# Router scores of the dense-expert stages on four column strips, turned back by one transpose

## The chip, the cores and the metric

The kernel runs on one core of a Trainium2 chip. The metric is the time on the device in microseconds of one execution. Three executions of the kernel before were timed.

## The reference

Two layers of a transformer act on x, 2 x 2048 tokens of 256 features in f32. The order is: a mixture of 32 experts, gated linear attention, the same mixture again, then a mixture of 8 experts, a mixing layer with a scan over time, and the mixture of 8 experts again. Each acts on a layer norm of x and is added to x. The change touches the mixture of 8 experts only, which stands in the kernel twice:

```python
expert_scores = x_flat @ router_w.T            # 4096 x 8, f32
top_scores, selected = jax.lax.top_k(expert_scores, 2)
top_scores = jax.nn.softmax(top_scores)
...
x1 = ragged_dot(xb, w1b, gs); x3 = ragged_dot(xb, w3b, gs)     # bf16
h = silu(x1) * x3
routed = ragged_dot(h, w2b, gs)
out = sum over the two experts of routed * top_scores
```

## The kernel before, in words

**Stages.** x stays in SBUF for the whole kernel, 32 tiles of 128 tokens. The stages follow one another: ffn0a, attn0 (project, attend), ffn0b, ffn1a, attn1, ffn1b. The last three are about 370 us of the span. ffn1a and ffn1b are the dense-expert stages: instead of sorting tokens they put every token through all 8 experts (512 hidden features in 4 tiles of 128) and multiply the hidden features by the token's gate, which is zero for the 6 experts that were not chosen.

**Blocks and rounds.** A stage works on 8 blocks of 512 tokens (BT = 4 tiles). The function staged runs a software pipeline of five steps: in one round the block j2 gets its statistics on VectorE (DVE), j1 is normalized on ScalarE (ACT), transposed and scored on TensorE (PE), j0 gets its gates on DVE, je goes through the up-projection and jy through the down-projection. Each engine has its own program, written out in the function work of that engine; engines wait for each other by semaphores only. The order of PE in one round is: wait for raw_kept, turn the gates of je (gates, ps_g), turn the scores of j0 (turn_scores, line 2271), up-projection m = 1 and spread 0, down-projection half 0, up 2 and spread 1, transpose x of j1 (pe_turn, line 276), up 3 and spread 2, down half 1, **scores of j1 (pe_score, line 2022)**, spread 3, up m = 0 of the next block. "Spread" (line 2299) copies the turned gates over the partitions of the hidden features.

**The router.** pe_score makes the raw scores transposed: the router's weights (256 features in two halves k, by 8 experts) are the stationary operand, the normalized block (128 features by 512 tokens) moves, and 8 partitions of ps_r by 512 tokens come out. act_keep_raw (line 2011) copies them to raw_t in SBUF. turn_scores (line 2271) turns them, 8 x 128 at a time, into 128 tokens by 8, four times. keep_logits (line 2214) copies the result to logits, on which DVE finds the two best (gates, 0 to 10: max, index, one-hot, weights, sum, and a split into two bf16 parts, line 2148). The gates of a block are then turned on PE in the next round.

**Around them.** In ffn1a, DVE also has the combine of the expert sums of ffn0b (lines 1351 to 1362): for each block two halves of 1 MB come in by DMA from SP's queue (line 1327) as soon as the half buffer is free. The first block of ffn1b is transposed and scored at the tail of attn1 already (dense.pe_turn, dense.pe_score). ExpertWeights.load brings the weights in during the attention stage; DenseFirst holds the router's buffers. In attend, GpSimd (POOL) starts with three memsets of 128x512. At line 1902 of that stage there are matmuls of a kind with those of the change: four heads, each with its own 32 columns of weights and its own 128 moving columns, into four groups of 32 partitions:

```python
for n in range(P // DV):
    h = k * (P // DV) + n
    ins = mm(ps_o[n * DV:(n + 1) * DV, k, s, :],
             v_row[:, p, s, h * DV:(h + 1) * DV], att[:, p, s, h, :],
             start=False, stop=True, skip_group_check=True)
```

Of the kernel before, what the change touches and what calls it, by code (L numbers as in the profile page):

```python
# [12 lines left out]
ACT = mybir.ActivationFunctionType  # L13
AX = mybir.AxisListType

P = 128
D = 256
KD = D // P
# [4 lines left out]
BT = 4  # L23
BN = BT * P
# [6 lines left out]
C_IDENT = 0  # L31
# [47 lines left out]
def after(eng, sem, count):  # L79

    if not isinstance(count, int) or count > 0:
        eng.wait_ge(sem, count)


def number(b):

    return b, b % 2, b // 2
# [1555 lines left out]
class ExpertWeights:  # L1643


    def __init__(self, nc, sc, con, w, lent):
        self.nc, self.con, self.w = nc, con, w
        self.lent = lent
        self.wr = sc.sb("router1", [P, KD, E1])
        self.w1 = sc.sb("w1", [P, KD, H1], BF16)  # L1650
        self.w3 = sc.sb("w3", [P, KD, H1], BF16)
        self.w2 = sc.sb("w2", [P, NM1, D], BF16)
        self.landed = sc.sem("expert_weights_landed")
# [4 lines left out]

    def load(self):
        w, start = self.w, self.nc.sync.dma_start  # L1660
        start(self.wr[:], w["router1T"].rearrange("(k p) n -> p k n", p=P)).then_inc(self.landed, 16)
        for n, key in enumerate(("w1", "w3")):
            start(self.raw[n].rearrange("p (k n) -> p k n", k=KD),
                  w[key].rearrange("(k p) e f -> p k (e f)", p=P)).then_inc(self.landed, 16)
        start(self.raw[2].rearrange("p (m d) -> p m d", m=NM1),
              w["w2"].rearrange("(m p) d -> p m d", p=P)).then_inc(self.landed, 16)
# [19 lines left out]
def attend(nc, name, x, con, w, qd, kn, kd, v, gT, decay, spare, ew, ahead):  # L1686


    with Scope(nc, name) as sc:
# [45 lines left out]
        with nc.Block() as block:  # L1735
# [12 lines left out]
            @block.gpsimd  # L1748
            def _(pool):
                g = nc.gpsimd  # L1750

                def stage(c, p):
                    after(pool, a_made, c - 1)
                    for n in range(2):
                        ins = g.tensor_tensor(q_even[:, p, :, n, :], at(qd, c),
                                        con[:, C_EVEN + n:C_EVEN + n + 1].unsqueeze(2).to_broadcast([P, 2, P]),
                                        ALU.mult)
                    ins.then_inc(staged, 1)

                def step(j, ahead, behind):  # L1760
                    c, p, i = j
                    if isinstance(c, int) and c == NCH:
                        return
                    if ahead:
                        stage(c + 1, 1 - p)
                        pool.wait_ge(s_added, c + 1)
                        pool.wait_ge(o_made, c + 1)
                        g.tensor_tensor(state_m[:], state[:], heads[:].unsqueeze(1).to_broadcast([P, 2, D]),  # L1768
                                        ALU.mult).then_inc(s_masked, 1)

                g.memset(ahead.zero, 0.0).then_inc(ahead.zero_set, 1)
                g.memset(state[:], 0.0).then_inc(zeroed, 1)
                g.memset(state_m[:], 0.0).then_inc(zeroed, 1)
                pool.wait_ge(zeroed, 2)
                pool.wait_ge(constants_made, 1)
                stage(0, 0)
                steps(pool, step)
# [168 lines left out]
E1 = 8  # L1946
# [20 lines left out]
class DenseFirst:  # L1967


    def __init__(self, nc, sc, name, x, con, ew, ps_t, ps_r, ln=None):  # L1970
        self.nc, self.x, self.wr, self.ps_t, self.ps_r = nc, x, ew.wr, ps_t, ps_r
        self.ln = ln or NormWithShift(sc, nc, x, con, BT, ps_t)
        if ln:
            ln.place(sc, ps_t)
        self.xb = sc.sb(name + "_xb", [P, 2, KD, BN], BF16)
        self.raw_t = sc.sb(name + "_raw_t", [E1, BN])
        self.raw_made = sc.sem(name + "_raw_made")
        self.raw_kept = sc.sem(name + "_raw_kept")
        self.xb_made = sc.sem(name + "_xb_made")
        self.b_made = sc.sem(name + "_b_made")  # L1980
        self.logits_made = sc.sem(name + "_logits_made")
        self.logits_kept = sc.sem(name + "_logits_kept")
# [24 lines left out]
    def act_keep_raw(self, j):  # L2007
        (b, p, i), act = j, self.nc.scalar
        act.wait_ge(self.raw_made, b + 1)
        after(act, self.logits_made, b)  # L2010
        act.activation(self.raw_t[:], self.ps_r[0:E1, :], ACT.Copy).then_inc(self.raw_kept, 1)

    def pe_turn(self, j):
        after(self.nc.tensor, self.xb_made, j[0])
# [2 lines left out]
    def pe_score(self, j):  # L2017
        (b, p, i), pe = j, self.nc.tensor
        pe.wait_ge(self.ln.xT_ready, b + 1)
        after(pe, self.logits_kept, b)  # L2020
        for k in range(KD):
            ins = pe.matmul(self.ps_r[0:E1, :], self.wr[:, k, :], self.ln.xT[:, p, k, :],  # L2022
                            start=k == 0, stop=k == KD - 1)
        ins.then_inc(self.raw_made, 1)


def ffn1(nc, name, x, con, ew, first, ps_a, opened, combine=None, x_out=None, load_next=None, following=None):
# [7 lines left out]
    with Scope(nc, name) as sc:  # L2035
        ps_t, ps_r = first.ps_t, first.ps_r
# [4 lines left out]
        ln, xb, raw_t = first.ln, first.xb, first.raw_t  # L2041
# [3 lines left out]
        logits = sc.sb("logits", [P, 2, BT, E1])  # L2045
# [26 lines left out]
        with nc.Block() as block:  # L2072
# [133 lines left out]
            @block.scalar  # L2206
            def _(act):
                opened.wait(act)
                s = nc.scalar

                def keep_logits(j):
                    b, p, i = j
                    act.wait_ge(logits_made, b + 1)
                    s.activation(logits[:, p], ps_r[:, 0:BT * E1].rearrange("p (t e) -> p t e", e=E1),
                                 ACT.Copy).then_inc(logits_kept, 1)

                def keep_ab(j, m):
                    c = NM1 * j[0] + m
                    act.wait_ge(a_made, c + 1)
                    after(act, prod_made, c + 1 - NM1)  # L2220
                    s.activation(silu[:, m], ps_a[:], ACT.Silu).then_inc(a_kept, 1)  # L2221
                    act.wait_ge(b_made, c + 1)
                    s.activation(b16[:, m], ps_b[:], ACT.Copy).then_inc(ab_kept, 1)  # L2223

                def work(j2, j1, j0, je, jy):
                    for m in range(NM1):
                        if je:
                            keep_ab(je, m)
                        if m == 0:
                            if j0:  # L2230
                                keep_logits(j0)
                            if je:
                                act.wait_ge(g_turned, je[0] + 1)
                                after(act, c_made, NM1 * je[0])
                                s.activation(gate_t[:], ps_g[:, 0:BN], ACT.Copy).then_inc(g_kept, 1)
                        if m < 2 and j1:
                            first.act_apply(j1, m)
                        if m == 1 and following and je and not j0:
                            following.act_normed(number(0))
                        if m == 2 and following and je and not j0:  # L2240
                            following.ln.act(number(0))
                        if m == 2:
                            if j0:
                                act.wait_ge(diff_made, j0[0] + 1)
                                after(act, g_step, G_STEPS * (j0[0] - 1) + 8)
                                s.activation(part[:, 0, :], diff[:], ACT.Tanh, scale=-0.5)
                                s.activation(part[:, 1, :], diff[:], ACT.Tanh, scale=0.5).then_inc(part_made, 1)
                            if j1:
                                first.act_turned(j1)
                    if j1:  # L2250
                        first.act_turned16(j1)
                        first.act_keep_raw(j1)
                    if following and je and not j0:
                        following.act_first()

                if combine:
                    first.act_turned(number(0))
                    first.act_turned16(number(0))
                    ew.cast_constants()
                    first.act_keep_raw(number(0))  # L2260
                staged(act, work, NB)

            @block.tensor
            def _(pe):
# [2 lines left out]

                def turn_scores(j):
                    b, p, i = j
                    for t in range(BT):  # L2270
                        ins = nc.tensor.transpose(ps_r[:, t * E1:(t + 1) * E1], raw_t[:, t * P:(t + 1) * P],  # L2271
                                                  con[0:E1, C_IDENT:C_IDENT + E1])
                    ins.then_inc(logits_made, 1)

                def gates(j):
                    b, p, i = j
# [582 lines left out]
```

## Time and profile before

| | us |
|---|---|
| median of 3 runs | 1130.85 |
| the runs | 1120.89, 1130.85, 1130.95 |
| span of the profiled execution | 1123.8 |
| PE busy | 1007.6 (90%) |
| DVE busy | 723.7 (64%) |
| ACT busy | 555.9 (49%) |
| POOL busy | 381.1 (34%) |
| stage ffn1a, with the start of its first block | about 746 to 858 |
| stage attn1, to the start of ffn1b | about 858 to 1022 |
| stage ffn1b | about 1022 to 1124 |

The profile is of one execution; it gives the span from its first to its last instruction and no time of its own beside that. Busy time of an engine is the union of its instructions. Matmul records overlap, since each is shown with its whole latency, so the distance from one start to the next tells more than the lengths. An f32 matmul stands as two records; a bf16 matmul or an f32 transpose as one.

### The profile page before, as it was taken

Reading aid. Unit: us, or ns where it says so; the run is one execution under the profiler, and the core shown is the slowest. Engines: PE = TensorE matmul, PEld = TensorE weight load, DVE = VectorE, ACT = ScalarE, POOL = GpSimd, SP = SyncE. Lnnn points to the kernel's source line nnn. Section 1 sums busy time; section 2 is a strip of 40 time slices with the busy share of each in tenths; the row PEclk is TensorE's granted clock in tenths of the full one; section 3 lists DMA queues with packets and bytes.
Section 4 is the critical chain, followed back from the end, with each engine's and each line's share of the span. In section 5 each row is a group of like instructions: output and inputs, shape, how many; then the busy total and the mean of one; then the engine's idle time right before and its main releaser. Section 6 shows DMA issues by size and latency. Waiting matters only on the chain. (4 is left out here: it accounts for less than half of the span.)

```text
span 1123.8 us, 17056 instructions
## 1 busy us (share of the span) xinstructions
PE 1007.6 (90%) x5096; PEld 601.3 (54%) x5096; DVE 723.7 (64%) x2533; ACT 555.9 (49%) x1066; POOL 381.1 (34%) x451
## 2 busy tenths in 40 slices
PE   7999799969999899998999998957888799995997
PEld 4756566545555466665756665532334456652343
DVE  4588333147885476666598422158887799974885
ACT  6621233325665654547712333226667655544884
POOL 3005777810000233224006787611111256531110
PEclk9999899989999699999999999977889999996999
DMA  9849988854440902004246888756420000000012
GB/s 323 330 161 312 165 225 203 152 167 150 150 150 0 346 6 89 37 38 158 91 157 116 179 207 196 141 178 204 145 75 1 1 0 0 1 1 0 24 53 75
DMA packets 79655, 140.71 MB, mean 125 GB/s; under 512 B 16304, under 2 KB 47392, under 8 KB 77472
## 3 DMA queue, kind: packets, MB, share of 16 engines
q1 hardware_dynamic: 64224, 117.57, 30.3%
q0 software_dynamic: 15360, 22.29, 13.3%
q8 instruction: 32, 0.52, 0.2%
q14 instruction: 39, 0.32, 0.1%
HBM read 82.17 MB, written 58.72 MB: 125 GB/s over the span
## 5 line engine op out<-in xcount | busy, mean ns | idle before, releaser
L737 POOL DMA_INDIRECT ffn_sums<-ffn0a_xT,ffn0a_into x40 | 62.7, 1567 | 18.8 <-issue 9.2
L737 POOL DMA_INDIRECT ffn_sums<-ffn0b_xT,ffn0b_into x40 | 62.6, 1564 | 14.5 <-issue 9.2
L2716 PE MATMUL main_ps_k<-mixing_first_xk,mixing_wk 128*128 128x512 f32 (+1 forms) x96 | 46.6, 609 | 4.2 <-POOL main_opened_mark L1961 4.2
L1768 POOL TENSOR_TENSOR attn_attend_state_m<-attn_attend_state,attn_attend_heads 128x512 f32<-128x512 f32 x15 | 19.1, 1273 | 87.2 <-DVE attn_attend_state L1810 81.6
L1193 DVE TENSOR_TENSOR ffn0b_h<-ffn0b_sg,ffn0b_ps_b 128x160 f32<-128x160 f32 x32 | 10.3, 321 | 55.7 <-ACT ffn0b_sg L1028 55.6
L2721 PE MATMUL attn_ps_r<-mixing_first_xr,mixing_wr 128*128 128x512 f32 (+1 forms) x96 | 45.1, 592 | 0.0
L1193 DVE TENSOR_TENSOR ffn0a_h<-ffn0a_sg,ffn0a_ps_b 128x160 f32<-128x160 f32 x32 | 10.3, 321 | 53.8 <-ACT ffn0a_sg L1028 53.7
L866 PE MATMUL ffn0b_ps_b<-ffn0b_early,main_x 128*128 128x160 f32 x256 | 42.2, 309 | 2.7 <-DMA main_x<-w_experts 2.3
L888 PE MATMUL ffn0b_ps_b<-main_x,ffn0b_h 128*32 128x256 f32 (+2 forms) x144 | 44.2, 408 | 0.0
L2290 PE MATMUL main_ps_k<-dense_first_xb,main_w 128*128 128x512 bf16 x128 | 41.7, 410 | 2.2 <-ACT ffn1a_silu L2221 1.0
L888 PE MATMUL ffn0a_ps_b<-main_x,ffn0a_h 128*32 128x256 f32 (+2 forms) x144 | 43.5, 403 | 0.0
L2731 PE MATMUL attn_ps_y<-mixing_wv,attn_out 128*128 128x256 f32 (+1 forms) x192 | 43.0, 379 | 0.0
L1789 DVE COPY_PREDICATED main_spare<-attn_attend_causal,attn_attend_ps_a 128x1024 f32<-128x1024 int32 x32 | 40.0, 1302 | 4.6 <-issue 3.0
L866 PE MATMUL ffn0a_ps_b<-ffn0a_early,main_x 128*128 128x160 f32 x256 | 41.6, 306 | 0.6 <-DMA main_x<-w_experts 0.6
L866 PEld LDWEIGHTS ffn0b_ps_b<-ffn0b_early,main_x 128*128 128x128 f32 x256 | 37.3, 193 | 8.2 <-DMA main_x<-w_experts 3.6
L2731 PEld LDWEIGHTS attn_ps_y<-mixing_wv,attn_out 128*128 128x128 f32 (+1 forms) x192 | 36.4, 190 | 8.9 <-issue 3.3
L866 PEld LDWEIGHTS ffn0a_ps_b<-ffn0a_early,main_x 128*128 128x128 f32 x256 | 36.9, 191 | 6.1 <-issue 4.2
L2022 PE MATMUL main_ps_k<-dense_ln_xT,main_router 128*8 128x512 f32 x64 | 35.1, 677 | 3.5 <-ACT dense_ln_xT L1999 3.5
L1351 DVE TENSOR_TENSOR main_spare<-main_spare 128x1024 f32<-128x1024 f32 x28 | 34.1, 1217 | 6.0 <-POOL main_opened_mark L1961 5.9
L2592 DVE TENSOR_TENSOR_SCAN attn_st<-mixing_keep,mixing_first_carry,attn_kr 128x512 f32<-128x512 f32 (+1 forms) x24 | 31.9, 1329 | 8.5 <-ACT attn_kr L2666 8.5
L256 POOL TENSOR_TENSOR attn_head_ln_ve<-attn_head_ln_moments,attn_head_ln_eps 128x4 f32<-128x4 f32 x8 | 2.1, 268 | 103.8 <-DVE attn_head_ln_moments L232 103.8
L1810 DVE SCALAR_TENSOR_TENSOR attn_attend_state<-attn_attend_state,attn_decay,attn_attend_ps_s 128x256 f32<-128x256 f32 x32 | 13.9, 477 | 33.2 <-PE attn_attend_ps_s L1908 33.2
(497 smaller groups left out, 2691.5 us busy)
## 6 DMA issues: line engine op xcount, KB each, us to landing
main_spare<-ffn_sums SPq DMA_DIRECT2D x28, 1024.0 KB, 5.4
main_x<-w_experts SPq DMA_DIRECT2D x16, 1536.0 KB, 7.3
ffn_sums<-main_lent SPq DMA_DIRECT2D x36, 512.0 KB, 5.9
ffn_sums<-main_x SPq DMA_DIRECT2D x28, 512.0 KB, 3.9
ffn_rows<-ffn0a_early SPq DMA_DIRECT2D x8, 512.0 KB, 9.7
main_spare<-ffn_sums SPq DMA_DIRECT2D x8, 512.0 KB, 4.6
ffn_rows<-ffn0b_early SPq DMA_DIRECT2D x8, 512.0 KB, 2.8
x_out<-main_x SPq DMA_DIRECT2D x8, 512.0 KB, 2.9
```

The source lines that it names most:

```text
L737: g.indirect_dma_start(out=sums[:, :], out_offset=IndirectOffsetOnAxis(ap=into[:, at, j:j + 1], axis=0), in_=ys[:, n % NY, :], in_offset=N ...
L866: ins = mm(ps_b[:, p, j * CAP:(j + 1) * CAP], we[:, r, n, j, k * F:(k + 1) * F], xgT[:, k, e // ME % 2, e % ME].rearrange("p a b -> p (a b)"),
L888: ins = mm(ps_b[row:row + m, 2 + piece % 2, 0:D], eh[:, p, at:at + m], we[:, r, n, 2, :], start=True, stop=True)
L1193: v.tensor_tensor(eh[:, p, :], esg[:, p, :], ps_b[:, p, CAP:2 * CAP], ALU.mult).then_inc(eh_made, 1)
L1351: v.tensor_tensor(parts[:, half, 0:2], parts[:, half, 0:2], parts[:, half, 2:4], ALU.add)\
L1789: vec.copy_predicated(att[:, p, s].rearrange("p (r n) i -> p r n i", n=2), causal[:].unsqueeze(1).unsqueeze(1).to_broadcast([P, 4, 2, P]), ...
L2022: ins = pe.matmul(self.ps_r[0:E1, :], self.wr[:, k, :], self.ln.xT[:, p, k, :], start=k == 0, stop=k == KD - 1)
L2290: ins = mm(ps[:], wt[:, k, m * P:(m + 1) * P], xb[:, p, k, :], start=k == 0, stop=k == KD - 1)
L2592: v.tensor_tensor_scan(st[0:rows, m % 2], keep[0:rows, m:m + 1].to_broadcast([rows, BN]), kr[0:rows, m % 2], carry[0:rows, p, m:m + 1], AL ...
L2716: ins = mm(ps_k[0:rows, m % 2], wk[:, k, at:at + rows], xk[:, p, k, :], start=k == 0, stop=k == KD - 1)
L2721: ins = mm(ps_r[0:rows, m % 2], wr[:, k, at:at + rows], xr[:, p, k, :], start=k == 0, stop=k == KD - 1)
L2731: ins = mm(ps_y[:, t, :], out[0:rows, p, m, t * P:(t + 1) * P], wv[0:rows, m, :], start=m == 0, stop=m == NMH - 1)
```

## The change

The eight weight columns of the router are padded with zeros to 32, in a buffer that GpSimd sets to zero before the DMA fills the first eight. Each of the four tiles of 128 tokens gets its own matmul and its own 32 columns of the array: tile t writes the partitions 32 t to 32 t + 31 of ps_r, in columns 0 to 127. Where two matmuls of 512 moving columns stood there are eight of 128. The raw scores are then a square of 128 x 128 (strip t, expert) by (token), kept by one ACT instruction of 128 columns and turned by one transpose of 128x128. keep_logits reads the first 8 of each 32 columns.

```diff
--- before.py
+++ after.py
@@ -1646,7 +1646,7 @@
     def __init__(self, nc, sc, con, w, lent):
         self.nc, self.con, self.w = nc, con, w
         self.lent = lent
-        self.wr = sc.sb("router1", [P, KD, E1])
+        self.wr = sc.sb("router1", [P, KD, P // BT])
         self.w1 = sc.sb("w1", [P, KD, H1], BF16)
         self.w3 = sc.sb("w3", [P, KD, H1], BF16)
         self.w2 = sc.sb("w2", [P, NM1, D], BF16)
@@ -1658,7 +1658,7 @@
 
     def load(self):
         w, start = self.w, self.nc.sync.dma_start
-        start(self.wr[:], w["router1T"].rearrange("(k p) n -> p k n", p=P)).then_inc(self.landed, 16)
+        start(self.wr[:, :, 0:E1], w["router1T"].rearrange("(k p) n -> p k n", p=P)).then_inc(self.landed, 16)
         for n, key in enumerate(("w1", "w3")):
             start(self.raw[n].rearrange("p (k n) -> p k n", k=KD),
                   w[key].rearrange("(k p) e f -> p k (e f)", p=P)).then_inc(self.landed, 16)
@@ -1768,6 +1768,7 @@
                         g.tensor_tensor(state_m[:], state[:], heads[:].unsqueeze(1).to_broadcast([P, 2, D]),
                                         ALU.mult).then_inc(s_masked, 1)
 
+                g.memset(ew.wr[:], 0.0)
                 g.memset(ahead.zero, 0.0).then_inc(ahead.zero_set, 1)
                 g.memset(state[:], 0.0).then_inc(zeroed, 1)
                 g.memset(state_m[:], 0.0).then_inc(zeroed, 1)
@@ -1973,7 +1974,7 @@
         if ln:
             ln.place(sc, ps_t)
         self.xb = sc.sb(name + "_xb", [P, 2, KD, BN], BF16)
-        self.raw_t = sc.sb(name + "_raw_t", [E1, BN])
+        self.raw_t = sc.sb(name + "_raw_t", [P, P])
         self.raw_made = sc.sem(name + "_raw_made")
         self.raw_kept = sc.sem(name + "_raw_kept")
         self.xb_made = sc.sem(name + "_xb_made")
@@ -2008,7 +2009,7 @@
         (b, p, i), act = j, self.nc.scalar
         act.wait_ge(self.raw_made, b + 1)
         after(act, self.logits_made, b)
-        act.activation(self.raw_t[:], self.ps_r[0:E1, :], ACT.Copy).then_inc(self.raw_kept, 1)
+        act.activation(self.raw_t[:], self.ps_r[:, 0:P], ACT.Copy).then_inc(self.raw_kept, 1)
 
     def pe_turn(self, j):
         after(self.nc.tensor, self.xb_made, j[0])
@@ -2018,9 +2019,12 @@
         (b, p, i), pe = j, self.nc.tensor
         pe.wait_ge(self.ln.xT_ready, b + 1)
         after(pe, self.logits_kept, b)
+        strip = P // BT
         for k in range(KD):
-            ins = pe.matmul(self.ps_r[0:E1, :], self.wr[:, k, :], self.ln.xT[:, p, k, :],
-                            start=k == 0, stop=k == KD - 1)
+            for t in range(BT):
+                ins = pe.matmul(self.ps_r[t * strip:(t + 1) * strip, 0:P], self.wr[:, k, :],
+                                self.ln.xT[:, p, k, t * P:(t + 1) * P], start=k == 0, stop=k == KD - 1,
+                                skip_group_check=True)
         ins.then_inc(self.raw_made, 1)
 
 
@@ -2211,7 +2215,7 @@
                 def keep_logits(j):
                     b, p, i = j
                     act.wait_ge(logits_made, b + 1)
-                    s.activation(logits[:, p], ps_r[:, 0:BT * E1].rearrange("p (t e) -> p t e", e=E1),
+                    s.activation(logits[:, p], ps_r[:, 0:P].rearrange("p (t e) -> p t e", t=BT)[:, :, 0:E1],
                                  ACT.Copy).then_inc(logits_kept, 1)
 
                 def keep_ab(j, m):
@@ -2267,10 +2271,7 @@
 
                 def turn_scores(j):
                     b, p, i = j
-                    for t in range(BT):
-                        ins = nc.tensor.transpose(ps_r[:, t * E1:(t + 1) * E1], raw_t[:, t * P:(t + 1) * P],
-                                                  con[0:E1, C_IDENT:C_IDENT + E1])
-                    ins.then_inc(logits_made, 1)
+                    nc.tensor.transpose(ps_r[:, 0:P], raw_t[:], con[:, C_IDENT:C_IDENT + P]).then_inc(logits_made, 1)
 
                 def gates(j):
                     b, p, i = j
```

## Rows read from the trace of the kernel before

**Rows 1.** The page: first line.

```profile
span 1123.8 us, 17056 instructions
```

**Rows 2.** Windows table: us, PE, PEld, DVE, ACT, POOL busy, granted clock, DMA.

```profile
809.90:824.35 14.45, 12.01 (x56) 5.26 (x57) 12.96 (x50) 9.51 (x19) 1.65 (x4) 0.88 0.45 144
824.35:840.30 15.95, 13.57 (x57) 5.64 (x57) 13.17 (x50) 9.56 (x19) 1.73 (x5) 0.79 0.05 20
...
1033.60:1044.10 10.50, 8.74 (x41) 3.28 (x40) 7.61 (x41) 10.01 (x21) 1.23 (x3) 1.00 0.00 0
...
1077.40:1088.40 11.00, 10.69 (x56) 4.62 (x57) 9.25 (x44) 9.37 (x20) 1.71 (x4) 1.00 0.14 48
```

**Rows 3.** By source: matmul records of lines 2022 and 2271, min/median/max ns.

```profile
L2022 PE MATMUL main_ps_k<-dense_ln_xT,main_router x64: 592/592/1061, 749.9 to 1097.3; 128*8 128x512 f32 x64
...
L2271 PE MATMUL main_ps_k<-main_con,dense_first_raw_t x64: 198/202/272, 754.1 to 1099.7; 8*128 8x8 f32 x64
```

**Rows 4.** Timeline of PE, one round of ffn1b: start, length, work, idle before.

```profile
1084.98 1.88 PE L2022 MATMUL main_ps_k<-dense_ln_xT,main_router 128*8 128x512 f32 x4
...
1087.55 0.59 PE L2290 MATMUL ffn1b_ps_b<-dense_first_xb,main_w 128*128 128x512 bf16 x2
1088.43 0.38 PE L2280 MATMUL ffn1b_ps_g<-main_ident,ffn1b_split 128*16 128x128 bf16 x4 [0.28 <-issue]
```

**Rows 5.** Timeline of DVE and ACT, same round.

```profile
1084.71 1.40 DVE L227 BATCH_NORM_STATS2 dense_ln_stats<-main_x 128x6 f32 x4
...
1088.15 0.18 DVE L2148 TENSOR_TENSOR ffn1b_split<-ffn1b_gate,ffn1b_split 128x32 bf16<-128x32 f32 x1
...
1089.19 0.20 ACT L2214 ACTIVATE ffn1b_logits<-main_ps_k 128x32 f32<-128x32 f32 x1 [0.35 <-PE main_ps_k L2271]
```

**Rows 6.** Timeline of PE in the attention stage: column strips of 32.

```profile
443.02 0.32 PE L1902 MATMUL attn_attend_ps_o<-main_spare,attn_attend_v_row 128*32 128x128 f32 x4
...
443.02 0.43 PE L1902 MATMUL attn_attend_ps_o<-main_spare,attn_attend_v_row 128*32 128x128 f32 x8
443.38 0.49 PE L1898 MATMUL attn_attend_ps_o<-attn_attend_q_all,attn_attend_state_m 128*128 128x128 f32 x2
```

**Rows 7.** Groups by line and shape: full 128 by 128 transposes.

```profile
L276 PE MATMUL main_ps_t<-main_con,mixing_ln_xn 128*128 128x128 f32 x64 | 8.4, 274 | 0.6 <-ACT mixing_ln_xn L2498 0.6
```

**Rows 8.** Timeline of PE and DVE, start of ffn1a.

```profile
749.87 3.45 PE L2022 MATMUL main_ps_k<-dense_ln_xT,main_router 128*8 128x512 f32 x4 [1.17 <-ACT dense_ln_xT L1999]
...
759.88 3.57 PE L2022 MATMUL main_ps_k<-dense_ln_xT,main_router 128*8 128x512 f32 x4 [1.17 <-ACT dense_ln_xT L1999]
...
755.72 1.21 DVE L1351 TENSOR_TENSOR main_spare<-main_spare 128x1024 f32<-128x1024 f32 x1
```

**Rows 9.** SP's queue and the DMA view, start of ffn1a (last column: us to landing).

```profile
748.75 2.29 SPq L1327 DMA_DIRECT2D main_spare<-ffn_sums  x2
...
main_spare<-ffn_sums SPq DMA_DIRECT2D x4, 1024.0 KB, 5.5
```

**Rows 10.** Timeline of PE and DVE, start of ffn1b.

```profile
1028.90 3.58 PE L2022 MATMUL main_ps_k<-dense_ln_xT,main_router 128*8 128x512 f32 x4 [1.11 <-ACT dense_ln_xT L1999]
1032.41 0.86 PE L2290 MATMUL main_ps_k<-dense_first_xb,main_w 128*128 128x512 bf16 x2
...
1028.59 0.19 DVE L2148 TENSOR_TENSOR ffn1b_split<-ffn1b_gate,ffn1b_split 128x32 bf16<-128x32 f32 x1
```

**Rows 11.** Timeline of PE and DVE, round before the last scores are turned.

```profile
1099.13 0.39 PE L2280 MATMUL ffn1b_ps_g<-main_ident,ffn1b_split 128*16 128x128 bf16 x4
...
1097.59 0.18 DVE L2148 TENSOR_TENSOR ffn1b_split<-ffn1b_gate,ffn1b_split 128x32 bf16<-128x32 f32 x1
```

**Rows 12.** Timeline of PE, tail of attn1.

```profile
1006.64 1.88 PE L2022 MATMUL main_ps_k<-dense_ln_xT,main_router 128*8 128x512 f32 x4
```

**Rows 13.** Timeline of PE, ffn1a after its longest idle time.

```profile
778.52 0.59 PE L2280 MATMUL ffn1a_ps_g<-main_ident,ffn1a_split 128*16 128x128 bf16 x4 [3.41 <-DVE ffn1a_split L2148]
```

**Rows 14.** Timeline of POOL, start of the attention stage.

```profile
371.40 2.33 POOL L1755 TENSOR_TENSOR attn_attend_q_even<-attn_qd,main_con 128x256 f32<-128x256 f32 x4 [3.18 <-DVE attn_attend_heads L1824]
```

## The prediction

> **What bounds the kernel now.** I began with the page for the span [rows 1], then cut both dense-expert stages into rounds (one block of 512 tokens each) with the windows table, and last followed single rounds in the timeline, because an engine's share of the span says nothing about a wait that alternates between four engines. What the reader is to see: in ffn1a a round takes 14.45 to 15.95 us and DVE is busy for 13 of them; in ffn1b it takes 11.0 us, PE is busy for 10.69 and DVE for 9.25 [rows 2]. PE looks like the bound of ffn1b, and the scores are 1.88 us of its round [rows 4]. But the timeline shows a second chain that arrives just later. In the round that ends at 1088.43 PE has finished the last up-projection at 1088.14 and then stands idle for 0.28 us before it turns the gates [rows 4]. What it waits for is the gate split on DVE, begun at 1088.15 and done at 1088.33 [rows 5]. DVE gets there from the block statistics at 1084.71 without a gap that the scores could close: those start before the scores of that round do (1084.98), and read x alone. So the loop of a full round is: gates turned on PE, scores turned, logits kept on ACT, apply and the SiLUs on ACT, x turned on PE, up-projection, hidden product on DVE, statistics, gates, and back. **The score matmuls are not on it**; the four small transposes of the scores (line 2271) are, since ACT takes the logits (1089.19) right behind them [rows 5]. In ffn1a the same holds with more room: PE is idle for up to 3.41 us before the gates are turned, waiting for the split of DVE, which has the combine to do as well [rows 13].
>
> **The change part by part.** The sum is made against the profiled execution, whose span is 1123.8 us; no time of its own is given beside that span. The three runs (1120.89, 1130.85, 1130.95) lie on both sides of it, so that span and median differ by 7.05 us, 0.6%, for reasons that are no part of the change. I take differences from the trace and put them on the median. A measurement of this kernel can tell about 1% (11.3 us) from no change.
>
> Scores. Before: two matmuls of 128x512 f32 in four records, 1.88 us with the clock at its 2.4 GHz level [rows 4], and 3.45 to 3.58 us at 1.2 GHz, where the stages start [rows 8, 10]. After: eight matmuls of 128x128 on four strips of 32 columns, sixteen records. The trace has the very shape at line 1902, four heads with weights of 128x32, 128 moving columns, f32. Of its eight records four begin together and are over 0.32 us later, all eight take 0.43 us, and the next full matmul starts 0.36 us after the first [rows 6]. Two such groups make 0.72 us. The ends: if the second group only adds two further waves of 0.11 us (0.43 less 0.32), it is 0.65 us; if nothing overlaps, 1.88 us as now, or a little more for the loads of weights. I take 0.72, the shape being the same: **1.16 us saved per block**, and twice 0.72 against 3.58, so 2.1 us, at the low clock. The weights are padded with zeros, which changes neither columns nor records.
>
> The step in and out of strips lies inside that 0.36 us. The Trainium skill, "TensorEngine Tiling (Array Packing)", Key Properties, says that a change of tiling mode drains the engine, which speaks against a change that adds such steps between full-array matmuls. The page states no time for it. Since the group at line 1902 stands between full-array matmuls, the row has the drain in it; by the rule alone the gain would only be smaller than 1.16 us by an unknown amount.
>
> Where does 1.16 us count? Sixteen blocks have scores. Eleven of them lie under the DVE chain, and there PE only waits longer (0.28 us becomes about 1.4 us). Five places remain:
> - The tail of attn1, where PE is saturated and block 0 of ffn1b is scored [rows 12]: 1.16 us, for the output matmuls behind it start earlier and the stage ends with them.
> - The start of ffn1a. Block 0's scores take 3.45 us and 2.1 us of it go [rows 8]. DVE could then begin the first half of block 2's combine earlier than 755.72. That data was asked for at 748.75 and lands a median of 5.5 us later, at 754.25 [rows 8, 9], so the DMA is late next and 1.47 us at most are won. I take 1.4. Block 1's scores (759.88) lie beside this DVE work.
> - The start of ffn1b. The split of DVE is done at 1028.78, and PE runs alone from the scores at 1028.90 on [rows 10]: 2.1 us go. The up-projection at 1032.41 had 0.86 us because the clock rose in it [rows 10]; moved forward it falls wholly under the low clock, for which I take back 0.5. That leaves 1.6 us.
> - The last scored round of ffn1b. PE turns the gates at 1099.13 with no idle time before, and DVE's split was over at 1097.77 [rows 11]. The slack of 1.36 us is more than 1.16, so all 1.16 us count. The last such round of ffn1a has the same pattern (one row stands for the two): 1.16 us.
> Together 3 x 1.16 + 1.4 + 1.6 = 6.5 us.
>
> Turning the scores back. Four transposes of 8x8 (0.20 us a record [rows 3]) in a row become one of 128x128, of which such a record takes 0.27 us [rows 7]. From the gates' transposes (1088.43) to the logits (1089.19) 0.76 us pass now [rows 4, 5], 0.38 of them for the gates. I estimate 0.1 us saved in each of 12 rounds, 1.2 us; the ends are 0.15 us each and, if the load of 128 columns of weights comes late, a loss of 0.05.
>
> Keeping the raw scores on ACT shrinks from 512 to 128 columns and stays beside other work in full rounds. The logits are read with a stride, the same 32 numbers: nothing. The new memset of 128x64 on POOL comes ahead of three of 128x512 and is covered by the 3.18 us for which POOL then waits for DVE's constants [rows 14]; uncovered, it would be a fraction of a microsecond, once. The queue of SP gains nothing and loses nothing, as the router's DMA is the same bytes. No wait is added.
>
> Sum: 6.5 + 1.2 = **7.7 us**, span 1116.1, on the median 1123.2 us.
>
> **The rivals.**
> 1. The clock takes some of it back in ffn1a. PE's idle time there grows by 1.2 us a round. Already now low stretches follow it: the gates' transposes after 3.41 us idle take 0.59 us against 0.38 [rows 13, 4]. A round with granted clock 0.79 lasts 15.95 us, one with 0.88 lasts 14.45 [rows 2], so a longer low stretch is worth about 1.5 us. Three rounds of it leave 3.2 us: 1127.7. For it: the two rounds differ by chance of phase more than by idle time. Against: if the clock falls earlier in a longer idle time, part of the low stretch is spent idle.
> 2. Slower. In ffn1b the idle time before the gates, now 0.28 us, becomes 1.4 us, and the clock starts to fall there too. It decides if the clock falls at least once in six full rounds of ffn1b and four of ffn1a: ten times 1.5 us is 15, less 7.7 is a loss of 7.3 us: 1138.2. Against: the round 1033.60 to 1044.10 has PE idle for 1.8 of 10.5 us and keeps clock 1.00 [rows 2]. Nothing in the rows shows strips in particular holding it down, for line 1902 lies between full matmuls. Under about five falls it is not slower.
> 3. PE is the bound after all, and every block wins its score time: 16 x 1.16 + 2 x 0.9 for the two at the low clock, with 1.2 for the transposes, 21.6 us: 1109.3. The chain of waits would have to pass through PE wherever the idle time is 0.28 us. Against it is the split's end at 1088.33, 0.10 us before the gates.
> 4. The strips do not run together, or PE waits for the loads of weights: 16 records in a row take 1.9 us or more, and only the transposes win: 1129.7. Against: [rows 6].
>
> **How the numbers follow.** Forecast 0.50, rival 1 0.20, rival 2 0.09, rival 3 0.13, rival 4 0.08. The forecast's own range, with its bounds (1.23 and 1.0 us a score, 0.35 to 1.47 at the start of ffn1a, transposes) and one clock stretch more or less, is 1120 to 1127; the runs before differ by 10 us among themselves without any change, and the median of a few can fall on either side, which widens it to 1113. To leave out no more than 2 in 10 I take 1110 to 1132, which holds about half of rival 3. Faster by over 1% means under 1119.5: rival 3, and a part of the forecast through the spread of the runs, 0.28. Slower by over 1% means over 1142.2, which rival 2 reaches only at its upper end (more than twelve falls) or together with the spread of the runs, 0.05. The rest, 0.67, is within 1%.
>
> **What would show it.** Right: line 2022 with sixteen records per block in about 0.72 us, four starting together; idle time before the gates of about 1.4 us in ffn1b and 3.6 us in ffn1a; rounds of 10.9 us in ffn1b, unchanged save for 0.1; the gain gathered at the two starts, the two last scored rounds and the tail of attn1. Wrong: rounds of ffn1b of 9.9 us (rival 3), of over 12 us at a clock under 1.00 (rival 2), or scores of 1.8 us (rival 4). The weakest step is the clock at the starts of the stages, where scores are done sooner and the rise may come later.

## The result, and the profile after

The changed kernel takes 1123.86 us in the median of 20 runs (1118.17 to 1128.37), the kernel before 1128.07 us in 20 (1120.89 to 1136.92): the ratio is 0.9961, with a 95% interval of 0.9943 to 0.9979, some 4.4 us. A second measurement of the same kernel (changed_again) gave 0.9991 (0.9967 to 1.0016), 1.0 us, and its interval holds 1. So the change is worth 1 to 4.4 us by the two ratios, inside the 1% that the prediction counts as no difference.

The page of the changed kernel. The kernel before had a span of 1123.8 us [rows 1], and PE was busy for 1007.6 us. The profiled run of the changed kernel took 1118.18 us, 5.7 us less than the median of its 20 runs, so its trace shows a quick execution:

```profile
span 1116.3 us, 17327 instructions
...
PE 980.2 (88%) x5222; PEld 601.4 (54%) x5240; DVE 723.6 (65%) x2533; ACT 549.5 (49%) x1066; POOL 379.3 (34%) x452
```

Scores and turn by source (count, then min/median/max ns), which answer to [rows 3]:

```profile
L2025 PE MATMUL main_ps_k<-dense_ln_xT,main_router x256: 272/273/422, 747.7 to 1089.4; 128*32 128x128 f32 x128
...
L2274 PE MATMUL main_ps_k<-main_con,dense_first_raw_t x16: 327/346/476, 749.6 to 1091.2; 128*128 128x128 f32 x16
```

One full round of ffn1b on PE, as [rows 4] (start, length, work, idle time before):

```profile
1078.08 0.64 PE L2025 MATMUL main_ps_k<-dense_ln_xT,main_router 128*32 128x128 f32 x16
1078.65 0.38 PE L2300 MATMUL ffn1b_ps_c<-ffn1b_gate_t,main_pick 16*128 16x512 bf16 x1
...
1079.41 0.59 PE L2291 MATMUL ffn1b_ps_b<-dense_first_xb,main_w 128*128 128x512 bf16 x2
1081.53 0.38 PE L2281 MATMUL ffn1b_ps_g<-main_ident,ffn1b_split 128*16 128x128 bf16 x4 [1.52 <-issue]
```

The sixteen records of the scores end 0.64 us after they begin, and the next matmul starts after 0.57 us; before, the four records ended after 1.88 us [rows 4]. From the scores to the second half of the next up-projection (1079.41) 1.33 us pass against 2.57 us (1084.98 to 1087.55 in [rows 4]): 1.24 us saved, nothing hidden in the change to strips and back. What follows is the point: idle time before the gates of 1.52 us, where there were 0.28 us.

DVE and ACT in that round, as [rows 5]:

```profile
1077.81 1.40 DVE L227 BATCH_NORM_STATS2 dense_ln_stats<-main_x 128x6 f32 x4
...
1081.25 0.18 DVE L2152 TENSOR_TENSOR ffn1b_split<-ffn1b_gate,ffn1b_split 128x32 bf16<-128x32 f32 x1
...
1082.21 0.20 ACT L2218 ACTIVATE ffn1b_logits<-main_ps_k 128x32 f32<-128x32 f32 x1 [1.51 <-PE main_ps_k L2274]
```

From the statistics to the second half of the split DVE needs 3.44 us, as before (1084.71 to 1088.15 in [rows 5]). PE turns the gates right after it. From the gates to the logits it is 0.68 us instead of 0.76 [rows 4, 5].

Two neighbouring rounds of ffn1b in the windows table, columns as in [rows 2]:

```profile
1047.40:1059.51 12.11, 10.40 (x64) 5.07 (x66) 9.25 (x44) 9.03 (x19) 1.70 (x4) 0.86 0.14 47
1059.51:1070.58 11.07, 9.18 (x64) 4.58 (x66) 9.23 (x44) 8.96 (x19) 1.65 (x4) 1.00 0.14 47
```

A round with granted clock 1.00 lasts 11.07 us, as before (11.03 to 11.11). The round ahead of it has 0.86, where the five rounds of ffn1b in the trace of before have 1.00, and lasts 12.11 us.

### The profile page after: what moved, and what is told of

Same layout as the page of the kernel before. It is cut to its first block and busy times, and to the rows that moved or that the text cites. A ratio compares the mean times of both kernels' runs of the same rounds, so it can differ in the third digit from the quotient of the medians.

```text
span 1116.3 us, 17327 instructions
## 1 busy us (share of the span) xinstructions
PE 980.2 (88%) x5222; PEld 601.4 (54%) x5240; DVE 723.6 (65%) x2533; ACT 549.5 (49%) x1066; POOL 379.3 (34%) x452
## 5 line engine op out<-in xcount | busy, mean ns | idle before, releaser
L2291 PE MATMUL main_ps_k<-dense_first_xb,main_w 128*128 128x512 bf16 x112 | 39.2, 423 | 4.7 <-issue 1.9
L1924 PE MATMUL attn_attend_ps_w<-attn_attend_wo,attn_attend_cent 128*128 128x256 f32 x128 | 31.9, 394 | 2.1 <-DVE attn_attend_cent L1805 2.1
```

Source lines behind the costliest of these rows:

```text
L1924: ins = mm(ps_w[:, s, :], cent[:, 1 - p, k, s, :], wo[:, k, :], start=k == 0, stop=k == KD - 1)
L2291: ins = mm(ps[:], wt[:, k, m * P:(m + 1) * P], xb[:, p, k, :], start=k == 0, stop=k == KD - 1)
```

## Where the time went, place by place

The stages are cut at the first instruction of PE and at the first transpose of the gates in each round. A full round here is one with statistics, scores and an up-projection; the first of each stage has no down-projection yet. Beside the changed kernel's trace stand those of the second measurement (changed_again) and of the experiments below in which the place is unchanged.

| place | before | changed | other traces with the change there |
|---|---|---|---|
| start of ffn1a | 17.87 | 16.60 | 17.35, 16.64, 16.77 |
| first full round of ffn1a | 13.91 | 14.58 | 15.12, 16.00, 15.19 |
| next four full rounds | 61.78 | 60.09 | 60.04, 60.68, 60.06 |
| last scored round, ffn1a | 11.96 | 10.47 | 10.48, 10.53, 10.51 |
| round after it, ffn1a | 8.35 | 8.16 | 8.16, 8.18, 8.16 |
| tail of attn1, scores to start of ffn1b | 16.26 | 16.25 | 16.26 |
| start of ffn1b | 10.73 | 8.71 | 8.71, 8.71, 8.71 |
| first full round of ffn1b | 10.49 | 10.77 | 10.77, 10.59, 10.76 |
| next four full rounds | 44.31 | 45.19 | 43.97, 45.05, 43.97 |
| last scored round, ffn1b | 10.70 | 9.38 | 9.38, 9.38, 9.38 |
| round after it, ffn1b | 8.35 | 8.17 | 8.17, 8.17, 8.17 |

(Other traces, in this order: changed_again, tail_order, tail_thrice; in the tail of attn1 changed_again alone.)

The last scored rounds win 1.3 to 1.5 us each, in every trace, and the rounds after them 0.2 us each. The start of ffn1b wins 2.0 us, 0.1 to 0.3 of which the following round gives back. The start of ffn1a wins 0.5 to 1.3 us, and the following round gives back 0.7 to 2.1, so the two together win nothing that can be told. The column of before is one trace; before_fill, which has the old scores and no fillers up to that place, has 18.71 us at the start of ffn1a, so that start varies by itself by as much as its gain. The tail of attn1 wins nothing.

**The tail of attn1.** In the kernel before, the output matmuls followed the scores [rows 12] at once:

```profile
1008.50 5.43 PE L2731 MATMUL attn_ps_y<-mixing_wv,attn_out 128*128 128x256 f32 x24
...
1006.43 1.92 ACT L2673 ACTIVATE attn_yn<-attn_ps_y,attn_y_shift,attn_rstd 128x256 f32<-128x256 f32 x4
```

PE and ACT of the changed kernel:

```profile
1000.61 0.65 PE L2025 MATMUL main_ps_k<-dense_ln_xT,main_router 128*32 128x128 f32 x16
1002.46 5.43 PE L2732 MATMUL attn_ps_y<-mixing_wv,attn_out 128*128 128x256 f32 x24 [1.20 <-ACT attn_yn L2674]
...
999.49 1.01 ACT L2006 ACTIVATE dense_first_xb<-main_ps_t 128x1024 bf16<-128x1024 f32 x1
1000.40 1.91 ACT L2674 ACTIVATE attn_yn<-attn_ps_y,attn_y_shift,attn_rstd 128x256 f32<-128x256 f32 x4
```

The output matmuls (line 2732) write a buffer that ACT reads in attn_yn, which is queued behind the bf16 copy of the turned block. Here attn_yn ends at 1002.31, PE starts 0.15 us later and has waited 1.20 us. Before, attn_yn ended at 1008.35 and PE started 0.15 us later too, while the scores ended at 1008.52: both were late at once, and making the scores faster could win next to nothing.

**The starts.** In ffn1a the DMA of the combine is late next, as a row of DVE shows, and then the split of DVE, on which PE waits:

```profile
752.11 1.22 DVE L1351 TENSOR_TENSOR main_spare<-main_spare 128x1024 f32<-128x1024 f32 x1 [0.71 <-DMA main_spare<-ffn_sums]
...
761.20 0.38 PE L2281 MATMUL ffn1a_ps_g<-main_ident,ffn1a_split 128*16 128x128 bf16 x4 [0.98 <-DVE ffn1a_split L2152]
```

In ffn1b the scores at the low clock (1.2 GHz) take 1.08 us instead of 3.58 [rows 10]:

```profile
1022.74 1.08 PE L2025 MATMUL main_ps_k<-dense_ln_xT,main_router 128*32 128x128 f32 x16 [1.11 <-ACT dense_ln_xT L2000]
...
1025.57 0.60 PE L2281 MATMUL ffn1b_ps_g<-main_ident,ffn1b_split 128*16 128x128 bf16 x4
```

## The experiments

**Does a full round wait for the scores?** The strip scores of blocks 2 to 6 of both stages are issued three times, to the same place:

```diff
+        for _ in range(self.times):
             for k in range(KD):
                 for t in range(BT):
...
+                        first.times = 3 if j2 and je else 1
                         first.pe_score(j1)
```

> The changed kernel, with the strip scores of blocks 2 to 6 of each dense-expert stage issued three times over (48 records, some 1.8 us, against 16 in 0.58 us), ten blocks in all; the other six blocks keep theirs. Theory (scores are not on the loop of a full round): 12 us more of PE work change nothing; idle time before the gates goes back from 1.55 us to about 0.3 us in ffn1b, rounds stay at 11.0 to 11.1 us, ratio to the kernel before 0.996 as for the changed kernel, or lower by up to 0.002 if the shorter idle time keeps the clock up. Rival (PE bounds every round): ten times 1.2 us come on top, 12 us, ratio about 1.007.

Measured: ratio 0.9970 (0.9950 to 0.9991), 12 runs. PE in a full round of ffn1b, and that stage's windows:

```profile
1075.50 1.52 PE L2027 MATMUL main_ps_k<-dense_ln_xT,main_router 128*32 128x128 f32 x48
...
1078.95 0.38 PE L2283 MATMUL ffn1b_ps_g<-main_ident,ffn1b_split 128*16 128x128 bf16 x4 [0.65 <-issue]
...
1045.92:1056.95 11.03, 10.22 (x98) 5.45 (x99) 9.20 (x44) 8.97 (x19) 2.11 (x6) 1.00 0.01 1
```

The 48 records take 1.45 us up to the next start, so 0.87 us and not 1.2 were added in each of ten rounds, and the rival's number becomes 8.7 us on top of the changed kernel, or 1.004. The round still lasts 11.03 us; only the idle time before the gates fell, to 0.65 us. The rival is out. One of the ten was longer, the first full round of ffn1b, with 12.17 us against 10.6 to 10.8 in the table and a granted clock of 0.73. The scores are not the reason: in the first 7 us of that round, ahead of the scores, the matmuls ran at the low clock, and PE still stood idle for 1.06 us before the next gates.

**Do the edges make the gain?** The counterpart: three times at blocks 0, 1 and 7 of ffn1a and 1 and 7 of ffn1b.

```diff
+                        first.times = 1 if j2 and je else 3
                         first.pe_score(j1)
...
+                    first.times = 3
                     first.pe_score(number(0))
```

> The counterpart of thrice_loop: the changed kernel with the strip scores issued three times over only at the edges, blocks 0, 1 and 7 of ffn1a and 1 and 7 of ffn1b; full rounds and the tail of attn1 stay changed. Theory (the gain is made at the edges): they give back 1.2 us at each last scored round and about 2.2 us at the low clock where a stage starts, 5 to 7 us in all; start of ffn1a 17.5 to 18 us instead of 16.6, start of ffn1b 10.7 to 10.9 us instead of 8.7, last scored rounds 10.6 instead of 9.4; ratio to the kernel before 1.000 to 1.002. Rival (every round's PE time counts alike): 5 of 16 blocks give back 5/16 of the gain, ratio 0.997.

Measured: 0.9984 (0.9970 to 0.9998), 12 runs. The last scored round of ffn1b, then the scores at the start of that stage with what follows them:

```profile
1093.60 1.52 PE L2027 MATMUL main_ps_k<-dense_ln_xT,main_router 128*32 128x128 f32 x48
...
1096.34 0.39 PE L2283 MATMUL ffn1b_ps_g<-main_ident,ffn1b_split 128*16 128x128 bf16 x4
```

```profile
1028.03 2.77 PE L2027 MATMUL main_ps_k<-dense_ln_xT,main_router 128*32 128x128 f32 x48 [1.11 <-ACT dense_ln_xT L2001]
1030.74 0.61 PE L2293 MATMUL main_ps_k<-dense_first_xb,main_w 128*128 128x512 bf16 x2
1031.18 0.59 PE L2293 MATMUL ffn1b_ps_b<-dense_first_xb,main_w 128*128 128x512 bf16 x2
```

The last scored round lasts 10.25 us against 9.38, all of the 0.87 us added, with no idle time before the gates. The last scored round of ffn1a lasts 12.93 us against 10.5, at a granted clock of 0.74 instead of 0.84, so only a part of its 2.4 us are the scores. The start of ffn1b lasts 9.56 us against 8.71: the scores take 1.7 us more, but the clock has risen when they end, and the next matmuls take 0.59 us where the changed kernel has 1.06. The start of ffn1a lasts 17.01 us against 16.60 to 17.35, and the round behind it got shorter. These are its windows, the changed kernel's and that of thrice_edges:

```profile
761.20:775.78 14.58, 8.81 (x48) 3.88 (x50) 12.42 (x49) 9.08 (x19) 1.95 (x5) 0.84 0.83 248
...
762.30:776.12 13.82, 7.38 (x49) 3.19 (x50) 12.65 (x49) 9.16 (x20) 1.97 (x5) 0.95 0.87 260
```

The clock there is 0.95, near the 0.94 of the kernel before. Start and round together take 30.83 us, against 31.18 to 32.64 with the short scores and 31.78 before: in these traces, the time saved on the scores is given back by the clock at this edge. The ratio is below what I expected (1.000 to 1.002), and the interval holds the rival's 0.997: three times the scores cost less than I had put on them. The rounds tell the two apart, the time alone does not.

**The tail of attn1, from both sides.** First three times the scores there:

```diff
+                        dense.times = 3
                         dense.pe_score(number(0))
+                        dense.times = 1
```

> The changed kernel with the one block scored in the tail of attn1 scored three times over, 1.16 us more of PE work there. Theory (that time is idle, waiting for attn_yn on ACT): the wait of 1.20 us before line 2732 falls to about 0.05 us, and from the first score of the tail to the start of ffn1b 16.25 us pass as before. Rival (as the prediction had it, PE sets the end of attn1): 17.4 us.

The trace, of a single run:

```profile
1005.50 1.52 PE L2027 MATMUL main_ps_k<-dense_ln_xT,main_router 128*32 128x128 f32 x48
1007.35 5.43 PE L2734 MATMUL attn_ps_y<-mixing_wv,attn_out 128*128 128x256 f32 x24 [0.33 <-ACT attn_yn L2676]
1021.76 0.47 PE L2276 MATMUL main_ps_k<-main_con,dense_first_raw_t 128*128 128x128 f32 x1 [8.98 <-POOL main_opened_mark L1962]
```

From 1005.50 to the start of ffn1b at 1021.76 it is 16.26 us: 0.87 us more of PE work cost nothing, and the wait fell by as much, to 0.33 us. Then ACT's order, which removes the wait:

```diff
-                    if jk and not jm:
-                        dense.act_turned16(number(0))
                     if jy:
                         y_normed(jy)
+                    if jk and not jm:
+                        dense.act_turned16(number(0))
```

> The changed kernel with one step of ACT's order moved: at the tail of attn1 the layer norm's apply (attn_yn) goes ahead of the bf16 copy of the turned block. Theory (in the tail the 1.2 us that the scores give back are lost to a wait of the last output matmuls for attn_yn, which is queued on ACT behind the 1.0 us copy): the wait of 1.20 us before line 2732 shrinks by about 0.9 us and the stretch from the scores of the tail to the start of ffn1b goes from 16.25 us to about 15.35 us. Rival (the DVE or POOL work of that tail is late anyway): the stretch stays at 16.25 us. In the time either is below what can be told, so the stretch of the trace decides.

```profile
1008.52 0.64 PE L2025 MATMUL main_ps_k<-dense_ln_xT,main_router 128*32 128x128 f32 x16
1009.76 5.46 PE L2732 MATMUL attn_ps_y<-mixing_wv,attn_out 128*128 128x256 f32 x24 [0.60 <-DVE attn_out L2603]
1024.20 0.48 PE L2274 MATMUL main_ps_k<-main_con,dense_first_raw_t 128*128 128x128 f32 x1 [8.98 <-POOL main_opened_mark L1962]
...
1007.40 1.91 ACT L2674 ACTIVATE attn_yn<-attn_ps_y,attn_y_shift,attn_rstd 128x256 f32<-128x256 f32 x4
1009.20 1.02 ACT L2006 ACTIVATE dense_first_xb<-main_ps_t 128x1024 bf16<-128x1024 f32 x1
```

The wait for attn_yn is gone, and the stretch is 15.68 us, 0.57 us shorter and not 0.9: DVE's attn_out is late next, by 0.60 us. fill_all and fill_tail below, with the same move, have 15.69 and 15.68 us. In the time this can't be seen: 0.9959 (0.9941 to 0.9977), 12 runs.

**What does the clock cost?** Filler matmuls into columns of ps_r that nothing reads, ahead of the gates:

```diff
+                def keep_busy(n):
+                    for _ in range(n):
+                        mm(ps_r[:, P:512], w1[:, 0, 0:P], w1[:, 0, 0:384], start=True, stop=True)
...
                         pe.wait_ge(raw_kept, j0[0] + 1)
+                    if j1 and jy:
+                        keep_busy(18 if combine else 7)
                     if je:
                         gates(je)
```

> The changed kernel with filler matmuls (bf16, 384 columns, into columns of ps_r that nothing reads) ahead of the gates in the full rounds, 18 in ffn1a and 7 in ffn1b, about 2.9 and 1.1 us at the 2.4 GHz level, inside the idle time of 3.7 to 4.3 and 1.55 us. Theory (low clock behind this idle time costs 1 to 1.5 us in each round it falls in): granted clock 1.00 in the full rounds of both stages, rounds of ffn1a 14.3 us or less against 14.5 to 15.6, ffn1b 11.0 in all; 5 to 8 us faster than the changed kernel, ratio to the kernel before 0.990. Rival (DVE alone sets the rounds of ffn1a, clock without effect): rounds as in the changed kernel, ratio 0.996; if fillers run at the low clock they delay the gates and it is slower.

Measured: 0.9910 (0.9882 to 0.9938), 6 runs, 1117.67 us. The same edit in the kernel before, with 11 fillers in ffn1a and none in ffn1b (there these columns hold scores that ACT has already copied):

> The kernel before with the same filler matmuls in ffn1a alone, 11 in each of the five full rounds (about 1.8 us at the 2.4 GHz level, inside 2.4 to 3.4 us of idle time). Theory: low clock after the idle time was there before the change too and cost about 1.5 us in most of the five rounds: 3 to 6 us faster than the kernel before, ratio 0.995 to 0.997, clock 1.00 in those rounds. Rival (the low clock matters only since the change): ratio 1.000.

Measured: 0.9961 (0.9944 to 0.9978), 12 runs, 1121.23 us. The same two rounds of ffn1a, first the changed kernel, then fill, then the kernel before with fillers:

```profile
775.78:791.01 15.23, 11.39 (x65) 5.57 (x67) 13.03 (x50) 9.10 (x19) 2.05 (x6) 0.82 0.48 156
...
805.84:821.39 15.55, 11.72 (x64) 5.61 (x66) 13.01 (x50) 9.13 (x19) 1.65 (x4) 0.80 0.44 137
```

```profile
780.75:794.50 13.75, 12.40 (x84) 6.32 (x84) 12.90 (x50) 9.12 (x19) 2.05 (x6) 1.00 0.53 171
...
808.66:822.41 13.75, 12.39 (x84) 6.32 (x84) 12.90 (x50) 9.08 (x19) 1.65 (x4) 1.00 0.47 151
```

```profile
780.93:794.84 13.91, 12.66 (x68) 5.71 (x68) 12.97 (x50) 9.49 (x19) 2.05 (x6) 1.00 0.53 168
...
809.08:822.98 13.90, 12.65 (x67) 5.70 (x67) 12.97 (x50) 9.39 (x19) 1.65 (x4) 1.00 0.48 151
```

With the clock at 1.00 these two rounds of ffn1a last 13.75 us each (13.9 in the kernel before); at 0.80 to 0.82 they last 15.2 to 15.6. DVE's busy time is the same in all (12.9 to 13.0 us). What the low clock does is seen on DVE of the changed kernel, in the first half of the round, behind PE's idle time:

```profile
779.06 0.69 DVE L2167 TENSOR_TENSOR ffn1a_h<-ffn1a_prod,ffn1a_ps_c 128x512 bf16<-128x512 bf16 x1 [0.95 <-PE ffn1a_ps_c L2300]
```

With fillers, the same instruction follows the one before it at once (782.64). The kernel before paid this too (its four rounds 61.78 us, with fillers 55.97; the changed kernel 60.09, with fillers 55.50). So in these rounds the low clock was an old cost, which the change neither made nor cured. With fillers in both, the change is worth 0.47 us in these four rounds, about what was forecast for the single transpose, and 3.6 us in the medians (1117.67 against 1121.23; fill has fillers in ffn1b too).

**The best version.** fill with tail_order's move, and with fillers at the starts, 10 and 5, into ps_y:

```diff
+                    if j1 and j0 and not je:
+                        keep_busy(10 if combine else 5, ps_y.rearrange("p t d -> p (t d)")[:, 0:384])
```

> The kernel fill, with tail_order's move on ACT, and with 10 fillers at the start of ffn1a and 5 at the start of ffn1b, behind the turned scores where PE has 4.2 and 2.35 us idle at the low clock. Theory: the clock rises before block 1's scores in both starts, which saves up to 2 us in each (transposes, scores and up-projection of block 1 at the 2.4 GHz level), and tail_order's 0.6 us come on top: 2 to 4 us faster than fill, ratio to the kernel before 0.987 to 0.989. Rival (at the starts ACT, DVE and the DMA of the combine are late anyway, or the clock rises no earlier): the ratio of fill, 0.991.

Measured: 0.9892 (0.9872 to 0.9912), 6 runs, 1115.04 us. The start of ffn1a with its fillers:

```profile
750.10:759.70 9.60, 6.66 (x35) 3.70 (x36) 8.65 (x32) 5.09 (x10) 1.50 (x4) 0.50 0.62 207
759.70:767.50 7.80, 4.87 (x29) 2.63 (x30) 6.49 (x26) 3.71 (x7) 0.94 (x3) 0.50 0.67 195
```

The clock did not rise, against what I expected: the granted clock is 0.50 (1.2 GHz) in both stretches. Without these fillers, and beside it the changed kernel once more:

> The kernel fill with tail_order's move and without fillers at the starts of the stages. Theory (the fillers at the starts, which did not raise the clock, brought nothing): ratio as that of fill_all within what can be told, 0.989 to 0.991, 5 to 7 us faster than the changed kernel; the stretch from the tail's scores to the start of ffn1b 15.7 us. Rival (the fillers at the starts did it): the ratio of fill, 0.991, or above.

> The changed kernel as it is, beside the next one on the same chip. Theory: about 6.8 us gained at the edges and by the single transpose, some 2 us of it given back by low clock in the full rounds, nothing in the tail of attn1: ratio to the kernel before 0.995 to 0.997. In the trace five full rounds of ffn1a last 74 to 77 us together. Rival (the first measurement, 0.9961, was noise and the change does nothing): 1.000.

Measured: fill_tail 0.9905 (0.9874 to 0.9935), 1114.63 us, 6 runs; changed_again 0.9991 (0.9967 to 1.0016), 1124.43 us, 12 runs. fill_tail and fill_all are the same within what can be told, so the fillers at the starts brought nothing. fill_tail is 9.8 us below changed_again, more than the 5 to 7 us that I expected, and 12.3 us below the kernel before of the same measurement. changed_again came out above what I expected (0.995 to 0.997), with 0.997 at the edge of its interval. Its five full rounds of ffn1a last 75.16 us, as expected.

## Why the prediction was right, and where not

The number was right (1123.2 forecast, 1123.86 measured), and so was the reason that decides: the scores lie beside the DVE chain in full rounds. But the size of the gain was forecast at 7.7 us and is 1 to 4.4 us. That the median met the forecast so closely is in part luck: the median of before moved from 1130.85 to 1128.07 with more runs, and 2.8 us of the forecast gain with it. Step by step:

- **1.16 us saved per block**, taken from line 1902: 1.24 us. Two groups in a row need 0.57 us, not 0.72, just below the 0.65 of the lower bound. At the low clock 2.5 us instead of 2.1. The rule on the drain of the engine at a change of tiling mode (the Trainium skill, "TensorEngine Tiling (Array Packing)", Key Properties) is no cost that shows in these 0.57 us.
- **Eleven blocks under the DVE chain**: shown by thrice_loop for ten of them. Idle time was forecast at 1.4 and 3.6 us and is 1.5 and 3.7 to 4.3 us.
- **Last scored rounds, 1.16 us each**: 1.3 to 1.5 us.
- **Start of ffn1b, 1.6 us**: 2.0 us, of which the next round gives back up to 0.3. The scores win 2.5, and the matmuls behind them, now at the low clock, cost 0.6 where 0.5 was forecast.
- **Tail of attn1, 1.16 us: wrong, it is nothing.** I took PE for saturated there and had not asked what its next matmuls wait for. ACT's attn_yn ended 0.17 us before the scores did, and PE starts 0.15 us after it. This is the step that failed, and it could have been read from the trace of before.
- **Start of ffn1a, 1.4 us**: the DMA is late next as forecast, and 0.5 to 1.3 us are won; the following round gives it back, at a granted clock of 0.72 to 0.84 instead of 0.94. thrice_edges has the clock back (0.95), and the time with it. The prediction named this as its weakest step and put no term in the sum for it: it is a second step that failed.
- **The turn, 0.1 us a round**: 0.08 us in full rounds. The record takes 0.33 us and more, not the 0.27 taken from [rows 7], but there is one instead of four. In the round after the last scores, which the sum left out, the turn wins 0.2 us.
- **Rival 1 and rival 2** were not what happened in ffn1a, where the four rounds are no longer than before. In ffn1b a low stretch that cost 1.1 us came in one round of changed and one of tail_order, and in none of changed_again, tail_thrice and thrice_edges, all with idle time of 1.5 to 1.6 us; with idle time of 0.28 to 1.06 us (before, before_fill, thrice_loop, and the three kernels with fillers) it came in none of these four rounds. That it comes from the idle time is likely and not shown.

The places add up to 6.0 us in the means of the traces (2.9 in ffn1a, 3.1 in ffn1b), more than the 1 to 4.4 us of the runs. A part of the difference is that the profiled runs were quick ones: that of changed_again took 1119.75 us, 4.7 us less than its median, as that of the changed kernel took 5.7 us less. The granted clock of whole runs points the same way: its median is 0.943 to 0.944 in the runs of before beside the experiments, and 0.937 in the 20 of the changed kernel, where the profiled one had 0.942 and the slowest (1128.37 us) 0.932. The rest stays open: the stretch between the two stages varies from 162.3 us (granted clock 0.97) to 166.4 us (0.94) among all traces, kernels with the same code there included, and there is one trace of the kernel before without fillers. What the transpose does by itself, with scores not on strips, was not tried.

## What to carry to other kernels

When an engine with 97% busy time in a round waits 0.28 us for another, its work is worth nothing there: look for the engine that ends just ahead of PE's next start, and count the gain only at the edges, where the second chain is missing. Before a gain at the end of a stage is counted, look at the buffer that the next instruction writes and at who still reads it. And where a rebalancing leaves the matmul engine idle in every round, the time may lie in its clock: 7 to 18 matmuls a round into a dead buffer were worth at least as much here as the change (0.39% by themselves in the kernel before, 0.51% on top of the changed kernel, against 0.39% and 0.09% for the change).

## What the runs showed of the hardware

- Matmuls on four column strips of 32 run together also when they follow one another in two accumulating groups: 16 records of 128 columns, f32, in 0.57 us, 48 in 1.45 us, that is 0.036 us and then 0.030 us a record. Before, the same scores were 4 records of 512 columns in 1.81 us to the next start, 0.45 us a record.
- Eighteen filler matmuls a round in the idle time of 3.7 to 4.3 us kept the granted clock at 1.00 through the four later full rounds of ffn1a; ten of them at the start of the stage left it at 0.50 there.
- At the start of ffn1a, scores of 3.45 and 3.57 us (before) or 2.79 us (thrice_edges) were followed by a round with a granted clock of 0.94 and 0.95, scores of 1.08 us by one with 0.70 to 0.84 in eight traces.
- The mean granted clock of a run and its time go together: 0.942 and 1118.18 us, 0.932 and 1128.37 us, in runs of the same changed kernel.
